# A fused gated feed-forward and linear attention kernel on eight cores: x added by GpSimd, the bias row computed inside the first tile, one q and one x^T buffer in phase 2, and the LayerNorm tiles of phase 1 spread over the group

**Profile.** How to read it: one execution, slowest core, us unless ns; L and a number is a source line. 1 busy time by engine, 2 the same in 40 slices (tenths; PEclk the granted TensorE clock), 3 DMA queues, 4 the chain that set the end, 5 groups by cost and what they waited for, 6 DMA issues and landing times.

```text
span 2125.8 us, 33407 instructions; the slowest of 8 cores (2114.0 to 2125.8 us)
## 1 busy us (share of the span) xinstructions
PE 1743.0 (82%) x10016; PEld 856.5 (40%) x10016; DVE 1550.5 (73%) x2776; ACT 797.3 (38%) x1202; POOL 548.9 (26%) x458
## 2 busy tenths in 40 slices
PE   2887887788882788888888888888888888888887
PEld 1333333333331344444444444444444444444443
DVE  7787877787762777777777777776777777777675
ACT  3455555554541333333333333333333333333332
POOL 5444444453431111111111111111111111111111
PEclk9998999998995999999999999999999999999999
DMA  9643444334327111111112111111111121111110
GB/s 203 169 122 118 118 125 136 123 106 129 96 76 179 35 46 47 64 40 46 46 40 69 42 45 40 46 54 57 41 46 45 45 66 40 46 46 46 65 31 30
DMA packets 147761, 157.48 MB, mean 74 GB/s; under 512 B 95617, under 2 KB 116097, under 8 KB 147330
## 3 DMA queue, kind: packets, MB, share of 16 engines
q1 hardware_dynamic: 140162, 146.95, 23.0%
q0 software_dynamic: 7424, 8.40, 2.7%
HBM read 124.40 MB, written 39.32 MB: 77 GB/s over the span
## 4 chain that ended last, share of the span: by engine, by line
PE 27%; DVE 26%; issue 12%; DMA 2%; ACT 1%; DVEq 1%; POOL 0%; ACTq 0%; POOLq 0%
PE psD L1054 12%; PE psH L1018 6%; PE psG L1015 6%; DVE bsc L844 5%; DVE hs L838 3%; DVE hs L859 3%; DVE brs L850 3%; DVE psD L884 2%; DVE bsc L847 2%; DVE hs L861 2%; DVE xf L859 2%; DMA wP<-wpT 2%; ACT hs L948 1%; DVE xres L888 1%; PE psT L1039 1%
## 5 line engine op out<-in xcount | busy, mean ns | idle before, releaser
L1054 PE MATMUL psD<-wdT,hqT 128*128 128x512 bf16 x1408 | 378.6, 415 | 81.7 <-DVE xres L888 81.7
L802 POOL TENSOR_TENSOR hq<-hs,bsc 128x512 bf16<-128x512 f32 x192 | 189.3, 986 | 986.2 <-DVE hs L861 986.2
L1015 PE MATMUL psG<-wgT,xqT 128*128 128x512 bf16 (+1 forms) x1536 | 336.9, 362 | 1.0 <-DVE xres L899 1.0
L1018 PE MATMUL psH<-wuT,xqT 128*128 128x512 bf16 (+1 forms) x1536 | 335.5, 361 | 0.0
L940 ACT ACTIVATE zz<-hs 128x512 bf16<-128x512 f32 x192 | 114.2, 595 | 505.1 <-DVE hs L852 505.0
L838 DVE TENSOR_TENSOR hs<-hs,psH 128x512 f32<-128x512 f32 x192 | 123.3, 642 | 189.7 <-ACT hs L948 189.7
L1054 PEld LDWEIGHTS psD<-wdT,hqT 128*128 128x128 bf16 x1408 | 137.6, 104 | 233.8 <-issue 131.0
L1018 PEld LDWEIGHTS psH<-wuT,xqT 128*128 128x128 bf16 x1536 | 150.3, 98 | 154.0 <-issue 0.2
L1015 PEld LDWEIGHTS psG<-wgT,xqT 128*128 128x128 bf16 x1536 | 149.2, 98 | 155.2 <-issue 3.2
L310 POOL TENSOR_TENSOR ws<-ws,brs 128x1024 f32<-128x1024 f32 (+1 forms) x68 | 131.3, 1931 | 237.2 <-DVE ws L405 230.3
L948 ACT ACTIVATE hs<-psG 128x512 f32<-128x512 f32 x192 | 106.6, 555 | 222.9 <-PE psH L1018 222.9
(11 more groups left out here) (92 smaller groups left out, 2478.2 us busy)
## 6 DMA issues: line engine op xcount, KB each, us to landing
x_sb<-x SPq DMA_DIRECT2D x32, 512.0 KB, 5.3
xf<-x SPq DMA_DIRECT2D x32, 512.0 KB, 4.5
xres<-x SPq DMA_DIRECT2D x32, 512.0 KB, 3.6
out<-xres SPq DMA_DIRECT2D x64, 256.0 KB, 2.0
ws<-wg SPq DMA_DIRECT2D x22, 512.0 KB, 4.1
ws<-wu SPq DMA_DIRECT2D x22, 512.0 KB, 3.9
ws<-wd SPq DMA_DIRECT2D x16, 512.0 KB, 4.0
xnT_d<-xnT SPq DMA_DIRECT2D x8, 1024.0 KB, 6.8
```

Of the source, the lines that this page charges most:

```text
L802: e.tensor_tensor(dst.rearrange("p (b k) -> p b k", k=16), source(n).rearrange("p (b k) -> p b k", k=16), bsc2[:, n % 4, 0:nb].unsqueeze(2 ...
L1015: e.matmul(psG[m % 2][:, 0:w], xqT[:, j % 2, kc, :], wgT[:, kc, s0:s0 + w], start=(kc == 0), stop=(kc == KC - 1))
L1018: mm = e.matmul(psH[m % 2][:, 0:w], xqT[:, j % 2, kc, :], wuT[:, kc, s0:s0 + w], start=(kc == 0), stop=(kc == KC - 1))
L1054: mm = e.matmul(psD[:, 512 * h:512 * h + 512], hqT[:, m % 3, c, :], wdT[:, gk, 512 * h:512 * h + 512], start=(gk == 0), stop=(gk == DC - 1))
```

**Timings so far.**

| | before |
|---|---|
| median of 3 runs | 2127.17 us (2127.16 to 2127.94) |
| profiled execution, its own time | 2127.37 us |
| its span, slowest of 8 cores | 2125.8 us (cores 2114.0 to 2125.8) |
| TensorE matmul busy | 1743.0 us, 82% |
| VectorE busy | 1550.5 us, 73% |
| ScalarE busy | 797.3 us, 38% |
| GpSimd busy | 548.9 us, 26% |
| granted TensorE clock, mean of the core | 0.944 |

**Computes.**

```python
xn = layernorm(x)                                  # [16, 2048, 1024]
q, k, v = xn @ Wq.T, xn @ Wk.T, xn @ Wv.T          # 16 heads of 64
q, k = elu(q) + 1, elu(k) + 1
kv_state = einsum('bhnd,bhne->bhde', k, v); k_state = k.sum(axis=n)
attn = einsum('bhnd,bhde->bhne', q, kv_state) / maximum(q @ k_state, 1e-6)
local = conv3(xn, conv_w) + conv_b                 # 3 taps along the sequence
s = (attn + local) @ Wp.T + bp
# fp4(.) quantises and dequantises blocks of 16 along the last dimension
h = silu(fp4(xn) @ fp4(w_gate).T) * (fp4(xn) @ fp4(w_up).T)
g = silu(fp4(h) @ fp4(w_down).T)
return x + s * g
```

**Change tried.** In phase 2 VectorE only multiplies the projection by the gate, out of PSUM into a new SBUF tile `upd`; GpSimd adds it to `xres`. `psD` is free after the multiplication. The bias row moves from ahead of tile 0 to its third segment, and uses `psD` instead of `psG`. `qT` and `xr` have one buffer each instead of two. In segment 1 VectorE normalises the attention output before it ends the quantisation of segment 0; TensorE does the first half of the blend ahead of the transposes of segment 0, and ScalarE copies it out ahead of those. In phase 1 the tiles of the next group have their moments in slots 0, 3, 5 and 8, the shift and the normalisation a slot later, and the transposes a slot after that.

```diff
-        def tile_turned(s):
+        def tile_of(s):
             g, sp = divmod(s, 12)
-            i = GT * (g + 1) + sp - 8
-            return i if sp >= 8 and i < NT else None
+            i = GT * (g + 1) + (0, 3, 5, 8).index(sp) if sp in (0, 3, 5, 8) else NT
+            return i if i < NT else None
...
 vector1, each slot s
                     if w is not None:
                         back(w)
+                    if tile_of(s - 1) is not None:
+                        shift(tile_of(s - 1))
                     if s:
                         leave(s - 1)
                     if w is not None and w + 2 < NW:
                         front(w + 2)
-                    i = GT * (g + 1) + sp - 7
-                    if 7 <= sp < 11 and i < NT:
-                        moments(i)
-                        shift(i)
+                    if tile_of(s) is not None:
+                        moments(tile_of(s))
...
 scalar1: evac_x(tile_of(s - 2)) ahead of evac_w(task_of(s - 1)), norm(tile_of(s - 1)) last
 tensor1: turn(("x", tile_of(s - 2))) at the head of slot s instead of tile_turned(s) at its end
...
 sync2
-            e.wait_ge(bp_lo, 1)
-            e.dma_start(out=bpr[32:33, :], in_=bplo).then_inc(bp_in, 16)
             for j in range(NT):
                 if j + 1 < NT:
                     load_x(j + 1)
-                    load_q(j + 1)
-                    load_r(j + 1)
                 if j:
+                    load_q(j)
+                    load_r(j)
+                if j == 0:
+                    e.wait_ge(bp_lo, 1)
+                    e.dma_start(out=bpr[32:33, :], in_=bplo).then_inc(bp_in, 16)
+                else:
                     finish(j - 1)
...
 gpsimd2
+            def finish(j):
+                for h in range(2):
+                    cs = slice(512 * h, 512 * h + 512)
+                    e.wait_ge(upd_up, 2 * j + h + 1)
+                    if h == 0:
+                        e.wait_ge(xres_in, 16 * (j + 1))
+                    e.tensor_tensor(xres[:, cs], xres[:, cs], upd[:, cs], ALU.add).then_inc(out_up, 1)
...
+                if kind == "h" and k == 3 and j:
+                    finish(j - 1)
                 output(n)
...
 vector2
-            def finish(j):
+            def update(j):
                 for h in range(2):
                     cs = slice(512 * h, 512 * h + 512)
                     e.wait_ge(prj, 2 * j + h + 1)
-                    s_.up(e.tensor_tensor(psD[:, cs], psD[:, cs], gs[:, cs], ALU.mult))
-                    e.wait_ge(s_.sem, s_.n)
-                    if h == 0:
-                        e.wait_ge(xres_in, 16 * (j + 1))
-                    e.tensor_tensor(xres[:, cs], xres[:, cs], psD[:, cs], ALU.add).then_inc(out_up, 1)
+                    if j:
+                        e.wait_ge(out_up, 2 * (j - 1) + h + 1)
+                    e.tensor_tensor(upd[:, cs], psD[:, cs], gs[:, cs], ALU.mult).then_inc(upd_up, 1)
...
                     front(n)
+                    if k == 1 and j:
+                        attend(j - 1, 2)
                     if k or j:
                         back(n - 1)
-                    if k == 1 and j:
-                        attend(j - 1, 2)
...
+                    if k == 2 and j == 0:
+                        bias_row()
                     if k == 3 and j:
-                        finish(j - 1)
+                        update(j - 1)
...
 scalar2
+                    if k == 2 and j:
+                        evac_a(j - 1, 0)
                     if m >= 0:
                         evac_h(m // NSEG, m % NSEG)
                     if k == 2 and j:
-                        evac_a(j - 1, 0)
                         evac_a(j - 1, 1)
...
 tensor2
-                if k == 0 and j:
-                    e.wait_ge(out_up, 2 * j)
+                if k == 0:
+                    if j:
+                        e.wait_ge(upd_up, 2 * j)
+                    else:
+                        e.wait_ge(bp_row, 2)
...
             turn_x(0)
-            e.wait_ge(wp_in, 16)
-            (the 16 matmuls of the bias row into psG)
-            e.wait_ge(bp_row, 2)
             for j in range(NT):
...
                 gate_up(j, 2)
-                turn_h(j, 0)
                 if j:
                     blend(j - 1, 0)
+                turn_h(j, 0)
+                if j == 0:
+                    bias_sum()
+                else:
                     down_h(j - 1, 5)
                     blend(j - 1, 1)
```

More of the change, by code:

```diff
@@ L131, in build_program @@
         for s in range(NSLOT):
+            if tile_of(s - 2) is not None:
+                turns.append(("x", tile_of(s - 2)))
             if task_of(s - 1) is not None:
                 turns.append(("w", task_of(s - 1)))
-            if tile_turned(s) is not None:
-                turns.append(("x", tile_turned(s)))
         turn_before = {key: turns[n - 1] for n, key in enumerate(turns) if n}
@@ L262, in sync1 @@
                         store_wd(task_of(s - 1))
[L263 to L266, removed]
+                    if tile_of(s - 1) is not None and tile_of(s - 1) + 2 < NT:
+                        load_x(tile_of(s - 1) + 2)
                     if s and units_of(s - 1)[0][1] == "Q":
@@ L341, in gpsimd1 @@
                         output(w)
-                    i = GT * (g + 1) + sp - 7
-                    if 7 <= sp < 11 and i < NT:
-                        deviation(i)
+                    if tile_of(s) is not None:
+                        deviation(tile_of(s))
                     if sp == 1 and g and g % (ST // GT) == 0:
@@ L536, in scalar1 @@
                         leave(s - 1)
+                    if tile_of(s - 2) is not None:
+                        evac_x(tile_of(s - 2))
                     if task_of(s - 1) is not None:
@@ L539, in scalar1 @@
                     w = task_of(s)
-                    i = GT * (g + 1) + sp - 7
                     if w is not None and w + 1 < NW:
                         absolute(w + 1)
[L543 to L546, removed]
+                    if tile_of(s - 1) is not None:
+                        norm(tile_of(s - 1))
                     if sp == 8 and (g + 1) % (ST // GT) == 0:
@@ L584, in tensor1 @@
                     g, sp = divmod(s, 12)
+                    if tile_of(s - 2) is not None:
+                        turn(("x", tile_of(s - 2)))
                     for u, kind, a, b in units_of(s):
@@ L610, in tensor1 @@
                             turn(("w", task_of(s - 1)))
-                    if tile_turned(s) is not None:
-                        turn(("x", tile_turned(s)))
                     if sp % 2 == 0 and 2 <= sp <= 8:
@@ L664, in build_program @@
         xres = sb("xres", [P, D])
+        upd = sb("upd", [P, D])
         xq = sb("xq", [P, D], BF16)
@@ L671, in build_program @@
         gs = sb("gs", [P, D], BF16)
-        qT = sb("qT", [P, 2, KC, P], BF16)
-        xr = sb("xr", [P, 2, KC, P + 4], BF16)
+        qT = sb("qT", [P, KC, P], BF16)
+        xr = sb("xr", [P, KC, P + 4], BF16)
         diag = sb("diag", [P, 3, KC, P], BF16)
@@ L697, in build_program @@
         xres_in = sem("xres_in")
-        qT_in = [sem(f"qT_in{k}") for k in range(2)]
-        xr_in = [sem(f"xr_in{k}") for k in range(2)]
+        qT_in = sem("qT_in")
+        xr_in = sem("xr_in")
         edge = sem("edge")
@@ L721, in build_program @@
         prj_up = sem("prj_up")
+        upd_up = sem("upd_up")
         out_up = sem("out_up")
@@ L743, in load_q @@
             def load_q(j):
[L744 to L747, removed]
+                if j:
+                    e.wait_ge(at_mm, 3 * j)
+                e.dma_start(out=qT[:], in_=qT_d[j // GT, :, :, (j % GT) * P:(j % GT + 1) * P]
+                            ).then_inc(qT_in, 16)
             def load_r(j):
-                if j >= 2:
-                    e.wait_ge(mix, 2 * (j - 1))
+                if j:
+                    e.wait_ge(mix, 2 * j)
                 lo = 2 if j % ST == 0 else 1
                 hi = P + 2 if j % ST == ST - 1 else P + 3
-                e.dma_start(out=xr[:, j % 2, :, lo:hi], in_=xnT_d[:, :, j * P - 2 + lo:j * P - 2 + hi]
-                            ).then_inc(xr_in[j % 2], 16)
+                e.dma_start(out=xr[:, :, lo:hi], in_=xnT_d[:, :, j * P - 2 + lo:j * P - 2 + hi]
+                            ).then_inc(xr_in, 16)
             def finish(j):
@@ L809, in bound @@
                 j, c = edges[n]
-                if j >= 2:
-                    e.wait_ge(mix, 2 * (j - 1))
-                e.memset(xr[:, j % 2, :, c:c + 2], 0.0).then_inc(edge, 1)
+                if j:
+                    e.wait_ge(mix, 2 * j)
+                e.memset(xr[:, :, c:c + 2], 0.0).then_inc(edge, 1)
             for t in range(3):
@@ L817, in gpsimd2 @@
                                 ).then_inc(diag_up, 1)
+            def finish(j):
[5 more added lines that the diff above has]
+                    e.tensor_tensor(xres[:, cs], xres[:, cs], upd[:, cs], ALU.add).then_inc(out_up, 1)
             bound(0)
```

(47 more changed lines are left out.)

**After the run.** New time over old: 0.9717, so faster.

| | before | after |
|---|---|---|
| median of 4 executions | 2127.56 us (2127.16 to 2130.51) | 2068.53 us (2067.92 to 2068.89, and one of 2118.56) |
| ratio of the times | | 0.9717, 95% interval 0.9701 to 0.9732 |
| profiled span, slowest core | 2125.8 us | 2066.6 us |
| TensorE, VectorE, GpSimd busy | 1743.0, 1550.5, 548.9 us | 1715.3, 1530.9, 643.5 us |

A forecast was written before the change was run, and what follows sets the result against it. The prediction judged each of three stages by the wait that ends last there: steady tiles 46, start of phase 2 17 and phase 1 30 us, together 93 us, so 2127 - 93 = 2034 us, in a range of 2000 to 2078 us.

The forecast's parts named there:

- Steady tiles: Phase 2, 31 tiles: psD free about 1.5 us earlier, TensorE's wait shrinking from 2.7 to about 1.2 us; 46 us.
- The engine of the addition: Phase 2: the additions on GpSimd, about 2 us a tile, fit into its idle time.
- The forecast's case for a slower result: Phase 2: GpSimd's additions and the earlier attention step cost 65 us against 17, about 2175 us; chance of slower 0.04.
- The new order around the blend: Phase 2: TensorE free up to 0.5 us sooner, but VectorE nearly full between segments 1 and 3; nothing counted.
- Tile 0: Start of phase 2: three segments run during the wait for wP, segment 3 begins near 683 us, not 700; 17 us.
- Phase 1: Transposed tiles' copy-out: spreading the tiles removes half of TensorE's 60.6 us wait, VectorE's work staying; 30 us.
- The single buffers: Phase 2: reloaded nearly a tile before their use, so they cost nothing.

**Why the prediction was right in its direction and too high by 34 us.**

**The main cause** of the 59 us: the changed kernel gives psD, the PSUM tile that the projection and the down products share, back to TensorE before x is added. The kernel before held TensorE 2.7 us in every tile until VectorE had multiplied and added both halves, and in nearly every tile the clock then fell to 1.2 GHz, so that eight down products took up to 3.57 us instead of 1.89. With the additions put back on VectorE out of psD, and nothing else changed, the changed kernel took about 2141 us instead of 2068.5, 2.5 us more a tile.

**Steady tiles, forecast 46 us, measured 61.** The step had the mechanism, psD free two additions of 0.8 us sooner, and missed part of the price. The wait did shrink, from 2.7 us a tile to 0.8 on average (72.6 us in 27 waits to 21.3 us in 15). What it left out is the clock. The experiment for it is the kernel before with ten useless matmuls in each of these waits: psD came no earlier, the granted clock went from 0.96 to 1.00, and the kernel ran 37 us faster. The clue stood in the page before: a down product took 415 ns on average where a projection product of the same shape took 383. The Trainium skill, page "TensorE: Matmul & The Clock Gate", section "HAM oscillation — how this bites in real kernels", describes a loop whose wait comes back each pass and so pays for a slow clock each pass; this trace agrees, with one fall in nearly every tile.

**The engine of the addition.** The forecast said that GpSimd's additions fit into its idle time. They do: 2.49 us for both in a tile, with no wait for them on TensorE. It did not say that GpSimd hardly matters. With both additions kept on VectorE, but after both multiplications, a tile took 42.99 us against 42.69: what pays is the order of the operations, not the engine. The Trainium skill, page "GPSIMD Engine Reference", section "4.1 Engine selection", puts an elementwise operation with two inputs at about twice VectorE's time; here one addition took 1.27 us against 0.69. The forecast's case for a slower result had GpSimd's additions hold up VectorE by 1 us a tile. That came nearly true: beside them a small operation of VectorE takes 1.00 us instead of 0.18, every tile. The gain from psD was not lost behind it. That case also left out the 30 us of phase 1 without saying so.

**The new order around the blend** (VectorE normalises the attention output before it ends the quantisation of segment 0, and TensorE does half of the blend earlier), **forecast 0.** The step said TensorE would be free up to 0.5 us sooner and VectorE would swallow it. In fact the order costs 0.5 us a tile: with it undone the changed kernel ran 0.9% faster (2048.08 us). The clock looks like the reason and is not. With the new order it falls in 13 of 29 tiles, with the old one it stays at 1.00; but the tiles with a fall took 42.59 us and those without 42.64, because the slow matmuls only use up a wait of 1.4 us for psD that the others have. VectorE sets the pace, and in the new order one small operation of it runs beside GpSimd and takes 0.60 us instead of 0.18, which fits the difference between two tiles at full clock, 42.38 and 41.95 us; no run changes that operation alone. With the additions as before, the new order, the single buffers and the rest of the change made a tile 0.4 us longer than in the kernel before, 45.15 against 44.72 us.

**Tile 0, forecast 17 us, measured 10.** The step took the load of wP to set the start of the bias row, at 677 us. A load that no row of before showed as a wait came last: x of tile 1. Before, it was issued behind the bias row, at 686.9 us, and read at 692.3 us without a wait. Now ScalarE needed it early and waited 11.0 us, because SyncE's queue had been standing for 31 us behind the down weights. With half of those weights issued after it the wait was 5.9 us and the first product of segment 3 came 5.1 us sooner after the transposes; the kernel was about 6 us faster.

**Phase 1, forecast 30 us, measured 9.5 us lost.** This step failed. It took half of TensorE's 60.6 us of waiting for copied-out transposes as removable. Two things happened. The first tile of group 1 moved from slot 7 to slot 0 of group 0. VectorE came to it at 50.2 us instead of 88.0, while its load was still queued behind the projection weights, and stood 18.6 us. With that group's tiles alone moved later the kernel ran 0.7% faster (2051.65 us). And in the other groups the wait did not go, it changed its name: 50.9 us for the copy-out between 110 and 540 us became 59.7 us for the normalisation between 130 and 540 us, and the group pitch fell only from 75.8 to 74.6 us. VectorE works 56 to 61 us of each group, and by the rows its lateness passes through GpSimd and ScalarE to TensorE wherever the tile is put; no run tests that. VectorE's wait for stores of q also grew, from 10.6 to 35.1 us in the same windows; whether more buffers for q would give that back was not tried.

**Luck.** That the time fell into the range of 2000 to 2078 us is partly luck. Phase 1 came out 40 us worse than forecast and tile 0 another 7; the steady tiles gave 15 us more, because of a slow clock that the forecast did not have. Without those 15 us the kernel would have ended above the range.

**The single buffers** of q and x^T cost nothing that shows: no wait of TensorE for their loads stands in the trace after.

**What to carry to other kernels.**

Price a wait that returns in every tile with the matmuls behind it: compare their mean with that of the same shape elsewhere, and look at the granted clock there. Then ask whether a later wait of the same engine would swallow the slow matmuls; if so they cost nothing. Release a PSUM bank before the work that no longer needs it; moving that work to another engine is second. When an operation is moved earlier, find every load it reads and the queue that issues it, above all in the first pass, where the bulk loads of the start still fill the DMA engines.

**What the runs showed of the hardware that was not expected.**

- Repeated waits of 2.6 to 2.9 us in a tile of 44.7 us, with TensorE busy for most of the rest, were enough for the granted clock to fall to half once in nearly every tile; useless matmuls in the wait held it at full, and saved 37 us of 2123.
- Two waits of 0.9 and 1.7 us, with which the clock stayed up while the first half of the blend stood between them, brought it down in 13 of 29 tiles when only 1.4 us of matmuls stood between them. Those tiles were no longer than the others.
- A VectorE operation on 128x32 elements took 0.18 us alone, 0.60 us where it began beside a GpSimd operation of 1.06 us, and 1.00 us beside GpSimd's additions.
- The issue of one 4 KB load stood 30.8 us on SyncE's queue behind 5.6 MB of weights, and with it every later load of that queue.
